# A decoder block on one core: the decayed query and key rows stored rate-major, decayed one rate at a time behind a drain

**Profiler page.** One profiled execution on the slowest core, in us unless ns is written; L12 is line 12 of the kernel. 1 busy time (PEld: TensorE's weight loads), 2 busy tenths in 40 slices (PEclk: granted clock), 3 DMA queues, 4 the chain that ended last, 5 costly groups with the idle time before them and its releaser, 6 DMA issues. The chain is left out here.

```text
span 4326.7 us, 179468 instructions
## 1 busy us (share of the span) xinstructions
PE 4020.0 (93%) x76738; PEld 2463.9 (57%) x76738; DVE 3162.3 (73%) x5200; ACT 2322.3 (54%) x5806; POOL 852.9 (20%) x1800
## 2 busy tenths in 40 slices
PE   7999999999999999999999999757878789999999
PEld 4666666666666666667676666523333334444443
DVE  4888888888888888888888888578999991212221
ACT  4667676766667676676776766444344331111110
POOL 1333232333323233232333323100000000000000
PEclk8999999999999999999999999878989899999999
DMA  2212122121212212122221211142323342000000
GB/s 76 70 55 70 57 75 63 63 69 57 77 50 77 69 57 77 56 70 64 69 68 58 75 57 64 41 141 62 102 86 85 102 122 88 18 12 29 0 20 10
DMA packets 133575, 277.28 MB, mean 64 GB/s; under 512 B 20860, under 2 KB 62352, under 8 KB 129328
## 3 DMA queue, kind: packets, MB, share of 16 engines
q1 hardware_dynamic: 132640, 265.60, 19.8%
q10 hardware_dynamic: 144, 0.20, 0.0%
HBM read 235.07 MB, written 30.67 MB: 61 GB/s over the span
## 5 line engine op out<-in xcount | busy, mean ns | idle before, releaser
L421 PE MATMUL a_pb<-a_x_t,a_w_qkv 128*128 128x512 f32 x1536 | 839.5, 638 | 19.3 <-DMA a_x_t<-in_x_t 8.8
L1319 DVE TENSOR_TENSOR a_nq<-a_nq,a_tot 128x1024 f32<-128x1024 f32 x320 | 392.6, 1227 | 127.9 <-PE a_pb L452 103.4
L1280 DVE SCALAR_TENSOR_TENSOR a_acc<-a_pb,a_taps,a_acc 128x511 f32<-128x511 f32 (+2 forms) x576 | 425.2, 738 | 47.2 <-ACT a_acc L864 18.2
L2078 PE MATMUL m_p_y<-m_h,k_ident_sb 128*128 128x512 f32 x512 | 282.3, 703 | 127.2 <-DVE m_h L2303 127.2
L2777 DVE TENSOR_TENSOR a_x_t<-f_gate,f_pb 128x512 f32<-128x512 f32 x128 | 88.0, 687 | 382.6 <-ACT f_gate L2701 382.6
L452 PEld LDWEIGHTS a_pb<-a_nq,a_ks 128*32 128x32 f32 x20480 | 213.2, 111 | 184.9 <-issue 148.9
L2701 ACT ACTIVATE f_gate<-f_pb 128x512 f32<-128x512 f32 x132 | 78.8, 597 | 410.8 <-PE f_pb L2642 274.5
L421 PEld LDWEIGHTS a_pb<-a_x_t,a_w_qkv 128*128 128x128 f32 x1536 | 240.1, 191 | 102.2 <-issue 70.1
L2297 DVE TENSOR_TENSOR_SCAN m_h<-m_da,m_h 128x2048 f32<-128x2048 f32 x64 | 283.1, 4424 | 6.4 <-ACT m_da L2221 1.0
L1683 POOL COPY a_apt<-a_apt_fine 32x256 f32<-32x256 f32 x256 | 100.5, 393 | 902.5 <-DVE a_apt_fine L1337 877.0
L2078 PEld LDWEIGHTS m_p_y<-m_h,k_ident_sb 128*128 128x128 f32 x512 | 111.8, 226 | 290.9 <-DVE m_h L2303 156.2
(11 more groups left out here) (332 smaller groups left out, 8826.3 us busy)
## 6 DMA issues: line engine op xcount, KB each, us to landing
a_rows<-rows SPq DMA_DIRECT2D x192, 512.0 KB, 3.7
a_amp_sums<-amp_sums SPq DMA_DIRECT2D x64, 508.0 KB, 3.6
attn_o<-a_o_t SPq DMA_DIRECT2D x64, 256.0 KB, 2.6
m_b_rows<-ssm_bc SPq DMA_DIRECT2D x64, 256.0 KB, 3.7
m_c_rows<-ssm_bc SPq DMA_DIRECT2D x64, 256.0 KB, 4.5
k_big<-attn_o SPq DMA_DIRECT2D x16, 1024.0 KB, 8.3
a_w_qkv<-in_w_qkv SPq DMA_DIRECT2D x48, 256.0 KB, 2.8
k_big<-in_w_gu SPq DMA_DIRECT2D x3, 1536.0 KB, 13.2
```

Of the source, the lines that this page charges most:

```text
L421: mm = nc.tensor.matmul(pb[:, V_BANK if i == P_V else KQ_BANK], w_qkv[:, i, k], x_t[:, k, b * T:(b + 1) * T], start=(k == 0), stop=(k == D ...
L1280: last = nc.vector.scalar_tensor_tensor(acc[:, i, d:T], src[:, 0:T - d], taps[:, i, 3 - d:4 - d], acc[:, i, d:T], ALU.mult, ALU.add)
L1319: last = nc.vector.tensor_tensor(part, part, spread(blocks, list(part.shape)), ALU.mult)
L2078: nc.tensor.matmul(p_y[:, et], ident[:], h[:, (b * DS + n) % 3, et], start=(n == 0), stop=(n == DS - 1), skip_group_check=True).then_inc(s ...
```

**Old kernel.**

| | before |
|---|---|
| median of 3 runs | 4328.46 us (4327.74 to 4328.92) |
| the profiled execution | 4328.46 us, its span 4326.7 us |
| PE busy | 4020.0 us (93%) |
| DVE busy | 3162.3 us (73%) |
| ACT busy | 2322.3 us (54%) |
| POOL busy | 852.9 us (20%) |
| attention stage | from the start to about 2820 us |
| L1319, decays of nq, levels 1 to 5 | 392.6 us busy, 320 instructions, mean 1227 ns |

**Task.**

```python
def step(S, inp):
    qt, kt, vt, bt, gt = inp
    Sd = S * gt[..., None]
    v_pred = jnp.einsum('bhk,bhkv->bhv', kt, Sd)
    S_new = Sd + jnp.einsum('bhk,bhv->bhkv', kt * bt[..., None], vt - v_pred)
    ot = jnp.einsum('bhk,bhkv->bhv', qt, S_new)
    return (S_new, ot)
...
o_fast = delta_rule(qs, k_unit, v, beta_fast, decay_fast)
o_slow = delta_rule(qs, k_unit, v, beta_slow, decay_slow)
o = lam[..., None] * o_fast + (1.0 - lam[..., None]) * o_slow
```

**Modification.**

`nq` is stored in the order r, k, t instead of k, r, t; every reader and writer indexes accordingly. `decay_nq` begins with a drain of VectorE. At level 0 the two multiplications keep their 1024 elements and take a view with one more dimension. At levels 1 to 5 the one multiplication of 1024 elements becomes two of 512, one for each rate, as level 6 (2 x 384 elements) has it already.

```diff
--- before.py
+++ after.py
@@ -450,13 +450,13 @@
                                 at = slice(c * P + g * BW, c * P + (g + 1) * BW)
                                 out = fine_psum(level)[block_of(g), i]
                                 mm = nc.tensor.matmul(out.rearrange("p k (s h) -> p k s h", h=hs),
-                                                      ks[:, n2, rate, at], right(nq[:, n2, :, rate, at], hs),
+                                                      ks[:, n2, rate, at], right(nq[:, n2, rate, :, at], hs),
                                                       start=True, stop=True, tile_position=(0, g * BW))
                         else:
                             for pair in range(2):
                                 lo, hi = lo_hi(pair)
                                 mm = nc.tensor.matmul(p32_psum[lo, i], ks[:, n2, rate, c * P + lo.start:c * P + lo.stop],
-                                                      nq[:, n2, :, rate, c * P + hi.start:c * P + hi.stop],
+                                                      nq[:, n2, rate, :, c * P + hi.start:c * P + hi.stop],
                                                       start=True, stop=True, tile_position=(0, lo.start))
                     mm.then_inc(product, 1)
 
...
@@ -1296,26 +1296,25 @@
 
                 def decay_nq(s, level):
                     hs, n2 = 1 << level, s.ring(0, 2)
+                    dve.drain()
                     dve.wait_ge(product, s.due(0, LEVELS, level + 1))
-                    both = nq[:, n2].rearrange("p k r t -> p k (r t)")
                     if level == 0:
                         dve.wait_ge(tot_ready, s.due(0, 1, 1))
-                        first = left(both, 1).rearrange("p k s h -> p k (s h)")
-                        nc.vector.tensor_tensor(first, first, spread(left(e1[:].rearrange("p r t -> p (r t)").unsqueeze(1), 1).rearrange(
-                            "p k s h -> p k (s h)"), [P, 2, T]), ALU.mult)
-                        then = right(both, 1).rearrange("p k s h -> p k (s h)")
-                        nc.vector.tensor_tensor(then, then, spread(tot[:, n2, sums_of(1)].unsqueeze(1), [P, 2, T]),
-                                                ALU.mult).then_inc(nq_decayed, 1)
+                        first = left(nq[:, n2].rearrange("p r k t -> p (r k) t"), 1).rearrange(
+                            "p (r k) s h -> p r k (s h)", r=2)
+                        nc.vector.tensor_tensor(first, first, spread(left(e1[:], 1).rearrange(
+                            "p r s h -> p r (s h)").unsqueeze(2), [P, 2, 2, T // 2]), ALU.mult)
+                        then = right(nq[:, n2].rearrange("p r k t -> p (r k) t"), 1).rearrange(
+                            "p (r k) s h -> p r k (s h)", r=2)
+                        nc.vector.tensor_tensor(then, then, spread(tot[:, n2, sums_of(1)].rearrange(
+                            "p (r s) -> p r s", r=2).unsqueeze(2), [P, 2, 2, T // 2]), ALU.mult).then_inc(nq_decayed, 1)
                         return
-                    if level == LEVELS - 1:
-                        for rate in (SLOW, FAST):
-                            part = right(nq[:, n2, :, rate], hs)[:, :, 1:TT]
-                            blocks = tot[:, n2, sums_of(level, slice(rate, rate + 1))].rearrange(
-                                "p (s two) -> p s two", two=2)[:, 1:TT, 0:1].unsqueeze(1)
-                            last = nc.vector.tensor_tensor(part, part, spread(blocks, list(part.shape)), ALU.mult)
-                    else:
-                        part = right(both, hs)
-                        blocks = tot[:, n2, sums_of(level)].rearrange("p (s two) -> p s two", two=2)[:, :, 0:1].unsqueeze(1)
+                    for rate in (SLOW, FAST):
+                        part = right(nq[:, n2, rate], hs)
+                        blocks = tot[:, n2, sums_of(level, slice(rate, rate + 1))].rearrange(
+                            "p (s two) -> p s two", two=2)[:, :, 0:1].unsqueeze(1)
+                        if level == LEVELS - 1:
+                            part, blocks = part[:, :, 1:TT], blocks[:, :, 1:TT]
                         last = nc.vector.tensor_tensor(part, part, spread(blocks, list(part.shape)), ALU.mult)
                     last.then_inc(nq_decayed, 1)
                     part = left(ks[:, n2], hs)
@@ -1445,7 +1444,7 @@
                     dve.wait_ge(silued, s.due(1, 3, P_Q + 1))
                     dve.wait_ge(rows_in, s.due(1, 48, landed))
                     need(dve, free, s.due(-1, count, count))
-                    part = nq[:, s.ring(1, 2), kind]
+                    part = nq[:, s.ring(1, 2), :, kind]
                     last = nc.vector.tensor_tensor(part, spread(kq[:, s.ring(1, 4), kind:kind + 1], [P, 2, T]),
                                                    rows[:, 2 * kind:2 * kind + 2], ALU.mult)
                     if kind == QUERY:
```

More of the change, by code:

```diff
@@ L214, in attn_stage @@
         rroot_rows = sb("rroot_rows", [P, T])
-        lgs = nq[:].rearrange("p n k r t -> p (n k r t)")[:, 0:3 * B * TT * BINS].rearrange("p (q i n) -> p q i n", q=3, n=BINS)
+        lgs = nq[:].rearrange("p n r k t -> p (n r k t)")[:, 0:3 * B * TT * BINS].rearrange("p (q i n) -> p q i n", q=3, n=BINS)
         g1 = o_sq[:].rearrange("p (k c) -> p k c", k=DC)
@@ L441, in products @@
                                 mm = nc.tensor.matmul(p64_psum[half_of(rate), c], ks[:, n2, rate, c * P:c * P + P // 2],
-                                                      nq[:, n2, :, rate, c * P + P // 2:(c + 1) * P],
+                                                      nq[:, n2, rate, :, c * P + P // 2:(c + 1) * P],
                                                       start=True, stop=True, tile_position=(0, rate * P // 2))
@@ L501, in recur_even @@
                         for rate in (SLOW, FAST):
-                            mm = nc.tensor.matmul(r_psum[:, rate], nq[:, m2, NEG_K, rate, chunk], state[:, rate],
+                            mm = nc.tensor.matmul(r_psum[:, rate], nq[:, m2, rate, NEG_K, chunk], state[:, rate],
                                                   start=True, stop=True)
@@ L532, in recur_odd @@
                         for rate in (SLOW, FAST):
-                            mm = nc.tensor.matmul(o_psum, state[:, rate], nq[:, m2, QUERY, rate, chunk],
+                            mm = nc.tensor.matmul(o_psum, state[:, rate], nq[:, m2, rate, QUERY, chunk],
                                                   start=False, stop=(rate == FAST))
```

**Forecast.** The prediction took VectorE's back-to-back stretch from the level-6 decay to the state copy as binding: three drains plus level 1's split, 0.56 us x 64 units = 36 us, partly absorbed to +32 us, 4360 us; range 4337 to 4382 us.

**Outcome.** Run time went up by 1.1%.

| | before | changed |
|---|---|---|
| median | 4328.1 us | 4372.11 us |
| lowest and highest run | 4315.27 and 4328.92 us | 4363.28 and 4378.86 us |
| ratio | 1 | 1.0109, 95% interval 1.0091 to 1.0128 |

The changed kernel is slower by 1.09%, some 47 us by the ratio (0.0109 x 4328.1), 44 us by the medians. The profiled execution has a span of 4376.2 us against 4326.7 us, 49.5 us more.

The account below looks back on a forecast made before the run.

Parts of the forecast that it names:

- its sum: Drains of levels 6, 0 and 1 plus level 1's split: 3 x 0.17 + 0.05 = 0.56 us per unit.
- waits for VectorE at two places of each unit: Attention stage: TensorE waits before the level-1 products and the transpose after the state copy; added VectorE time reaches it almost whole.
- The strongest counter-case: TensorE's instruction queue, 98% busy, is the real limit; added VectorE time eats slack, 4328 us stays; within 0.2%: chance 0.13.
- TensorE waits there 0.22 and 0.27 us: Per unit, TensorE waits about 0.22 us before the level-1 products and 0.27 us before the transpose for the copied state.
- the drains of levels 2 to 5 cost nothing: VectorE's waits for TensorE, 0.75 us before level 3, take up what levels 2 to 5 add.
- halving levels 1 to 5 costs little: Two operations of 512 elements instead of one of 1024 add 0.02 to 0.06 us; 0.05 us counted, for level 1.
- the new order of `nq` nothing: Level-0 and level-6 operations keep their sizes and TensorE's products only read at another stride: both given nothing.
- The size of a drain, 0.17 us: Ahead of a decay: next start moves from 0.09 us before the last end to 0.08 us behind it, some 0.17 us.
- a part would be absorbed: TensorE's two waits don't occur in all units, so 36 us was cut to +32 us.
- The forecast of +32 us: Whole kernel: 4360 us, +32 us; chance of slower 0.82.

**Why the prediction was right, and which term of its sum was too small.**

The main cause: an explicit drain of VectorE ahead of three decays (levels 6, 0 and 1) lengthens a stretch on which VectorE goes from one operation to the next and at two places of which (behind the level-0 decay and at the end, behind the state copy) TensorE waits for it. With only these three drains added to the kernel before, it took 1.0115 times as long (1.0095 to 1.0134), the same as with all seven and as much as the whole change (1.0109, 1.0091 to 1.0128).

Point by point:

- That TensorE, though busy 330.6 of 337 us, waits for VectorE at two places of each unit, and that VectorE's time ahead of them goes to it whole: right. The matmuls' waits at just these two places grew from 8.0 to 36.0 us and from 3.9 to 21.1 us, 45.2 us in all. The stretch from the copy ahead of level 6 to the state copy grew by 0.80 us and the unit by 0.82 us (0.68 us over all 64 units). The strongest counter-case, that a TensorE 98% busy is the limit and hides the rest, failed here: its busy time in the same window fell from 330.56 to 324.63 us at an unchanged clock of 1.00. The Trainium skill's page "Perfetto Trace Analysis", section "Tensor Engine Instruction (MATMUL, LD_WEIGHTS)", says that the profiler computes the end times of TensorE's instructions instead of observing them; no run here tests that. What decided was not the share but who comes last.
- That TensorE waits there 0.22 and 0.27 us: read from the weight loads. The matmuls behind them had stood idle for a median of 0.09 and 0.03 us in the kernel before. The conclusion holds all the same, since the level-1 products started within 0.1 us of the end of the level-0 decay in 54 of 64 units, and the transpose behind the state copy in 46 of 63.
- That the drains of levels 2 to 5 cost nothing, since VectorE waits for TensorE behind the state copy anyway: right. With only these four, the kernel took 1.0007 times as long (0.9986 to 1.0028), and VectorE's idle time before the level-3 decay fell from 0.76 to 0.56 us.
- That halving levels 1 to 5 costs little and the new order of `nq` nothing: right within what could be measured. The changed kernel without drains took 1.0012 times as long (0.9992 to 1.0031). Its trace shows +0.07 us on the stretch from level 1's two halves, for which the sum had 0.05 us, and +0.01 us elsewhere. The two parts were not run apart from each other.
- The size of a drain, 0.17 us: too small by a third on average, and the step that missed. It was put together from one drained pair (a short predicated copy, then a transpose) and the overlap of another, and taken for all three places. The drain's price is the overlap that it takes away plus the gap that it leaves (medians over the stage). Behind the transpose, ahead of level 6, it was 0.17 us as predicted (overlap 0.08, gap 0.09). Behind the convolution steps, ahead of level 0, it was 0.25 us, since there the gap is 0.16 us; the level-0 decay has two semaphore waits between drain and multiplication, the others one. Behind the predicated copy out of PSUM, ahead of level 1, it was 0.28 us, since there the next instruction had started 0.19 us before the copy ended. With 0.04 us more on the level-6 operations behind their drain, the three drains lengthened the stretch by 0.74 us instead of 0.51 us; with 0.06 us for the halves of level 1 it grew by 0.80 us instead of 0.56 us.
- That a part would be absorbed (36 us cut to 32 us) because TensorE's waits don't occur in all units: not shown. The three drains alone add 64 x 0.74 = 47 us to the stretch and cost 50 us by the ratio, 41 to 58 us by its interval; the whole change adds 64 x 0.80 = 51 us and costs 47 us, 39 to 55 us. So a few microseconds may be absorbed or none. In the view of waits the matmuls' waits become more (54 instead of 16, 47 instead of 11), but mostly because waits that were too short for a row now have one: TensorE started within 0.1 us of VectorE's end in 54 and 46 units before, and in 56 and 53 after.
- The forecast of +32 us was thus low and the result of +44 us (medians) to +47 us (ratio) inside the range, because the mechanism and the three places were right and only the price of a drain was too small.

The Trainium skill, "VectorE: DVE Perf Modes", section "The DRAIN you can't avoid", says that the next VectorE operation does not start until the pipe is empty, and adds that one that is not held starts earlier. In this kernel the second holds: without a drain the three decays start 0.08 to 0.19 us before the end of the operation ahead, and only an explicit drain opens a gap of 0.09 to 0.16 us. The Trainium skill says in the same page's section "Rules for kernel authors", of chained operations, that "DRAIN happens regardless". Read of explicit drains too, that would make the seven of them free; the kernel with them alone took 1.0115 times as long, so the measurement decides against that reading here.

**What to carry to other kernels.**

An explicit drain between two VectorE operations is not free: here 0.17 to 0.28 us each, so read its price from the overlap and the gap of that very pair of operations and not from another pair. What it costs the kernel is decided by its place: follow the engine from one wait to the next, and count only what lies on a stretch that ends in someone's wait for it. Seven drains in a unit cost 46 to 50 us, three of them the same 50 us, and the other four nothing that could be measured. A neighbour that is 98% busy does not absorb the delay if it already starts right behind this engine in most units (here within 0.1 us of the end of the decay in 54 of 64), even where its own idle time before that is too short to stand in the view of waits.

**What the runs showed of the hardware that I had not expected.**

- How far the next VectorE instruction overlaps the last one differs: 0.08 us before the end of a transpose, a multiplication or a convolution step (medians), 0.19 us before the end of the predicated copy that reads PSUM, where the level-1 decay follows (1529.66 plus 0.69 against a next start at 1530.16). The instruction ahead does not settle it alone: where the state update follows another such copy, it starts only 0.09 us before its end.
- The gap behind a drain differs as well: 0.09 us ahead of the decays of levels 6, 1 and 2, 0.16 us ahead of the level-0 decay. That is not because convolution steps stand ahead of level 0: behind the drains between these same steps the next step starts after 0.07 us, and a copy behind them after 0.09 us (medians). What sets the long gap apart is the program: two semaphore waits stand between the drain and the level-0 decay (`product` and `tot_ready`), one ahead of the other decays, and none between convolution steps. In the attention stage of the kernel before, the other pair with a drain and two waits between has 0.16 us too:

```profile
1512.67 0.42 DVE L1420 TENSOR_TENSOR a_gram<-a_pb,a_eye 128x256 f32<-128x256 f32 x1
...
1513.24 0.42 DVE L1426 TENSOR_REDUCE a_dots<-a_gram 128x8 f32<-128x256 f32 x1 [0.16 <-issue]
```

- No run changed the number of waits alone, so that they are the cause is likely and not shown. The timeline gives such a gap of 0.16 us the bracket `[0.16 <-issue]`; the shorter ones have no bracket and are found only by comparing start times.
- Dividing a float32 multiplication of 1024 elements into two of 512 costs 0.06 to 0.07 us from start to start at level 1: 1.14 to 1.21 us behind a drain, 1.16 to 1.22 us without one (medians over the stage).
